# One fused attention and expert block: three stages of the first block shifted by one group, copies and statistics reordered

## What was changed

In `block_a`, `normed` and `turn_src` of a group stay in step g + 2 but move from its front to its end (`normed` was at the end of step g + 1), and `back_q` and `back_k` move to step g + 3, so there is one step more at the end. ACT's order in a step is now: attention product, the two turned inputs, `evac_bq`, the two small copies, three exponentials, `evac_bk`, the fourth exponential, `normed`, the four copies of turned probabilities, `evac_src`. On DVE `reciprocals` of a group and `shifts` move behind `maximum` of the next step, `stats_in` ahead of `rotate_q`, and the aggregation of the residual's statistics, now a function `moments`, to the end of the step. On GpSimd `rotated` goes behind the first `sums`. One load of the context is issued earlier, and the waits that guard the buffers follow.

```diff
@@ -248,10 +248,11 @@
                          vec[:, V_B1:V_B1 + E * FC].rearrange("p (e c) -> p e c", e=E)).then_inc(tabled, 16)
             sp.wait_ge(fill_rdy, 2)
 
-            load_c(CR)
+            load_c(3)
+            load_c(4)
             for g in range(NG):
-                if g + CR + 1 < NG:
-                    load_c(g + CR + 1)
+                if g + 5 < NG:
+                    load_c(g + 5)
                 if g == 1:
                     sp.wait_ge(w_hi_sb, 16)
                     sp.wait_ge(w_lo_sb, 8)
@@ -367,8 +368,9 @@
             nc.scalar.activation(proj_t[:, :, :], r1[:, :], ACT.Copy).then_inc(vec_sb, 1)
             evac_v(0)
 
-            for g in range(NG + 2):
-                head, front, mid, rear = g < NG, g + 1 < NG, 1 <= g <= NG, 2 <= g
+            for g in range(NG + 3):
+                head, front, mid = g < NG, g + 1 < NG, 1 <= g <= NG
+                turn, back = 2 <= g <= NG + 1, 3 <= g
                 if g == 0:
                     weights_hi(0, r0)
                     weights_hi(1, r1)
@@ -377,21 +379,17 @@
                 if front:
                     evac_x(g + 1)
                     evac_c(g + 1)
-                if rear:
-                    evac_src(g - 2)
                 if g == 0:
                     weights_hi(2, r0)
                     weights_hi(3, r1)
                 if g == 1:
                     weights_hi(8, r0)
+                if back:
+                    evac_bq(g - 3)
                 if mid:
                     evac_rec(g - 1)
                 if head:
                     evac_neg(g)
-                if rear:
-                    evac_bq(g - 2)
-                if 2 <= g <= NG:
-                    evac_bk(g - 2)
                 if g == 0:
                     weights_hi(4, r0)
                     weights_hi(5, r1)
@@ -402,10 +400,16 @@
                     if g == 1:
                         weights_hi(10, r0)
                     exps(g, 1)
+                    exps(g, 2)
+                if 3 <= g <= NG + 1:
+                    evac_bk(g - 3)
+                if head:
+                    exps(g, 3)
+                if turn:
+                    normed(g - 2)
+                if head:
                     evac_probs(g, 0)
-                    exps(g, 2)
                     evac_probs(g, 1)
-                    exps(g, 3)
                     if g == 0:
                         weights_hi(6, r0)
                         weights_hi(7, r1)
@@ -413,6 +417,8 @@
                     if g == 1:
                         weights_hi(11, r0)
                     evac_probs(g, 3)
+                if turn:
+                    evac_src(g - 2)
                 if front:
                     evac_v(g + 1)
                 if g == 1:
@@ -420,8 +426,6 @@
                     weights_hi(13, r0)
                     weights_hi(14, r1)
                     weights_hi(15, r0)
-                if mid:
-                    normed(g - 1)
 
         @block.vector
         def _(dve):
@@ -516,6 +520,8 @@
                 dve.wait_ge(x1_sb, g + 1)
                 for b in range(GB):
                     nc.vector.bn_stats(stats1[:, b, :], x1[:, p, b, 0, :]).then_inc(st1, 1)
+
+            def moments(g):
                 if g >= 1:
                     dve.wait_ge(shift1_s, g)
                 for b in range(GB):
@@ -578,11 +584,17 @@
                     weights_lo(1, r1)
                 if head:
                     maximum(g)
+                if mid:
+                    reciprocals(g - 1)
+                if g >= 2:
+                    shifts(g - 2)
                 if g == 0:
                     weights_lo(2, r0)
                     weights_lo(3, r1)
                 if g + 2 < NG:
                     norm_x(g + 2)
+                if g + 3 < NG:
+                    stats_in(g + 3)
                 if g == 0:
                     weights_lo(4, r0)
                     weights_lo(5, r1)
@@ -596,12 +608,8 @@
                     weights_lo(7, r1)
                 if front:
                     rotate_k(g + 1)
-                if g + 3 < NG:
-                    stats_in(g + 3)
                 if mid:
-                    shifts(g - 1)
-                if head:
-                    reciprocals(g)
+                    moments(g - 1)
             last_back_k()
 
         @block.gpsimd
@@ -664,15 +672,16 @@
             for g in range(NG + 1):
                 if g + 2 < NG:
                     norm_ctx(g + 2)
+                if g < NG:
+                    sums(g, 0)
                 if g + 1 < NG:
                     rotated(g + 1)
                 if g < NG:
-                    sums(g, 0)
                     sums(g, 1)
-                if g >= 1:
-                    rstd_1(g - 1)
                 if g + 3 < NG:
                     rstd_of_inputs(g + 3)
+                if g >= 1:
+                    rstd_1(g - 1)
 
         @block.tensor
         def _(pe):
@@ -781,8 +790,10 @@
                 pe.wait_ge(rect_sb, g + 1)
                 if g == 0:
                     pe.wait_ge(w_hi_sb, 11)
-                if 1 <= g < NG - 1:
-                    pe.wait_ge(rear_sb, 3 * g)
+                if g == 1:
+                    pe.wait_ge(w_hi_sb, 16)
+                if 2 <= g < NG - 1:
+                    pe.wait_ge(rear_sb, 3 * (g - 1))
                 if g + 1 == NG:
                     pe.wait_ge(k_rdy, 3 * NG)
                 for b in range(GB):
@@ -801,7 +812,7 @@
 
             def turn_src(g):
                 pe.wait_ge(src_sb, g * GB + GB)
-                pe.wait_ge(enct_sb, g + 1)
+                pe.wait_ge(enct_sb, min(g + 2, NG))
                 if g == 0:
                     pe.wait_ge(w_hi_sb, 16)
                 if g >= 1:
@@ -864,8 +876,8 @@
                 if front:
                     turn_x(g + 1)
                     turn_c(g + 1)
-                if rear:
-                    turn_src(g - 2)
+                if back:
+                    back_q(g - 3)
                 if g == 0:
                     pe.wait_ge(w_lo_sb, 1)
                     weights(2, r0)
@@ -877,15 +889,11 @@
                     turn_rec(g - 1)
                 if head:
                     turn_neg(g)
-                if rear:
-                    back_q(g - 2)
                 if g == NG:
                     broadcast_rec(g - 1)
                     out_proj(g - 1)
                 if front:
                     front_q(g + 1, wq, f0)
-                if rear:
-                    back_k(g - 2)
                 if g == 0:
                     pe.wait_ge(w_lo_sb, 3)
                     weights(4, r0)
@@ -898,6 +906,8 @@
                     if g == 0:
                         pe.wait_ge(const, 5)
                     fold(g)
+                if back:
+                    back_k(g - 3)
                 if front:
                     pe.wait_ge(neg_sb, g + 1)
                     if g >= 1:
@@ -933,6 +943,9 @@
                     turn_probs(g, 3)
                 if front:
                     mask(g + 1, 2)
+                if turn:
+                    turn_src(g - 2)
+                if front:
                     front_v(g + 1)
                 if g == 1:
                     pe.wait_ge(x1_sb, 1)
```

More of the change, by code:

```diff
@@ L669, in _ @@
                 if g < NG:
-                    sums(g, 0)
                     sums(g, 1)
+                if g + 3 < NG:
+                    rstd_of_inputs(g + 3)
                 if g >= 1:
                     rstd_1(g - 1)
-                if g + 3 < NG:
-                    rstd_of_inputs(g + 3)
         @block.tensor
```

## The program it belongs to

```python
# 32 sequences of 128 tokens, width 128
x = x + _L0_xattn_ref(_layernorm(x), ctx_1024, mask_BxS2_bk0, ...)   # 4 heads of 32, one k and v for all, rope
x = x + _L0_ffn_ref(_layernorm(x), ...)                            # below
...
def _L0_ffn_ref(src, ...):
    qkv = src @ in_proj_w.T + in_proj_b          # attention over the 32 sequences, 16 heads of 8
    ...
    x = _ln(src + attn_out, ln1_g, ln1_b)
    ...                                          # softmax gate, best 2 of 8 experts, relu(tok @ w1) @ w2
    return _ln(x + moe_out, ln2_g, ln2_b)
```

## Where the time went without the edit

| what | us |
|---|---|
| median of three runs (lowest, highest) | 647.17 (643.83, 647.5) |
| the profiled execution: its own time | 640.81 |
| its span in the trace | 638.9 |
| PE busy, of the span | 478.6 |
| ACT busy / DVE busy / POOL busy | 273.4 / 274.6 / 263.2 |
| `scores` begins for groups 3, 4 and 7 | 106.80, 128.07, 170.45 |
| `attend` of the last group begins | 190.50 |
| first work of `block_b` | 216.47 |

### Profiler output for the unedited kernel

The page is one execution under the profiler, slowest core; times in us unless marked ns, Lnnn a source line. Parts: engine busy times, 40 slices in busy tenths (PEclk is TensorE's granted clock), DMA queues, the critical chain, the costliest instruction groups (busy, mean ns, idle before and its releaser), DMA issues.

```text
span 638.9 us, 15987 instructions
## 1 busy us (share of the span) xinstructions
PE 478.6 (75%) x6397; PEld 374.6 (59%) x6397; DVE 274.6 (43%) x1010; ACT 273.4 (43%) x494; POOL 263.2 (41%) x272
## 2 busy tenths in 40 slices
PE   2798999989885588888889874079999999991000
PEld 2666566556553356667667653069999999991000
DVE  5966466454512314635355454212212212232992
ACT  2255555545543455555554530034454454450332
POOL 2354245324421000145433455406556566563453
PEclk9889889889966689988899975579999999996555
DMA  7823996863301200121112211534687766733342
GB/s 212 267 49 122 381 373 228 307 237 139 128 5 34 67 3 3 36 70 45 50 57 61 70 43 56 199 111 131 201 247 209 223 211 198 229 107 110 104 119 61
DMA packets 67934, 87.92 MB, mean 138 GB/s; under 512 B 9134, under 2 KB 40569, under 8 KB 67861
## 3 DMA queue, kind: packets, MB, share of 16 engines
q1 hardware_dynamic: 61380, 77.93, 38.2%
q0 software_dynamic: 4992, 8.54, 4.1%
q10 hardware_dynamic: 1488, 0.43, 0.3%
HBM read 44.18 MB, written 42.94 MB: 136 GB/s over the span
## 4 chain that ended last, share of the span: by engine, by line
PE 44%; issue 6%; POOL 5%; ACT 5%; DVE 3%; DMA 2%; SPq 0%; POOLq 0%; ACTq 0%
PE bank L1805 13%; PE bank L1641 4%; PE bank_s L1663 3%; PE bank_s L1624 3%; POOL sorted_rows L1565 2%; PE bank L1681 2%; PE bank_s L1794 2%; PE bank_s L1796 2%; PE bank_s L1795 2%; PE bank L1794 2%; PE bank_s L1782 2%; PE bank L1796 2%; PE bank L1795 2%; ACT k_bd L1156 2%; PE bank L1688 1%
## 5 line engine op out<-in xcount | busy, mean ns | idle before, releaser
L1584 POOL DMA_INDIRECT expert_rows<-ex,k_bd x92 | 90.9, 988 | 83.7 <-DVE ex L1476 61.8
L1805 PE MATMUL bank<-k_bd,k_all 128*128 128x128 f32 x736 | 86.0, 275 | 0.0
L1805 PEld LDWEIGHTS bank<-k_bd,k_all 128*128 128x128 f32 x736 | 84.1, 192 | 0.1
L1565 POOL DMA_INDIRECT sorted_rows<-x_row,dest x64 | 62.3, 973 | 27.9 <-issue 17.3
L1242 ACT ACTIVATE k_all<-bank_s,k_bd 128x512 f32<-128x512 f32 x46 | 31.6, 688 | 80.9 <-PE bank_s L1796 80.8
L1469 DVE TENSOR_TENSOR x_lo<-bank_s,x_hi 128x512 fp32r<-128x512 f32 x23 | 15.9, 691 | 88.6 <-ACT x_hi L1234 88.6
L1554 POOL TENSOR_TENSOR rstd<-var,neg_half 128x4 f32<-128x4 f32 x8 | 8.3, 1032 | 93.1 <-DVE var L1344 93.1
L1641 PE MATMUL bank<-wv_m,src_all 128*32 128x128 f32 x1024 | 37.1, 286 | 10.9 <-ACT v_bd L1163 7.0
L1309 DVE TENSOR_REDUCE neg_max<-bank_s 128x16 f32<-128x512 f32 x32 | 20.6, 686 | 48.2 <-PE bank_s L1624 48.2
L1163 ACT ACTIVATE v_bd<-bank 128x512 f32<-128x512 f32 x32 | 18.7, 585 | 50.3 <-PE bank L1641 50.3
L1641 PEld LDWEIGHTS bank<-wv_m,src_all 128*32 128x32 f32 x1024 | 28.0, 114 | 17.5 <-ACT v_bd L1163 10.6
(11 more groups left out here) (219 smaller groups left out, 1122.9 us busy)
## 6 DMA issues: line engine op xcount, KB each, us to landing
sorted_rows<-fill SPq DMA_DIRECT2D x6, 3168.0 KB, 12.4
wr<-wtab_r SPq DMA_DIRECT2D x23, 512.0 KB, 4.6
k_bd<-wtab_f SPq DMA_DIRECT2D x23, 322.0 KB, 5.5
k_bd<-sorted_rows SPq DMA_DIRECT2D x23, 264.0 KB, 2.8
residuals<-x SPq DMA_DIRECT2D x8, 512.0 KB, 3.9
q_all<-expert_rows SPq DMA_DIRECT2D x8, 512.0 KB, 3.8
x_t<-in_x SPq DMA_DIRECT2D x8, 256.0 KB, 5.3
c_t<-in_ctx SPq DMA_DIRECT2D x8, 256.0 KB, 5.5
```

The lines of the kernel that those rows point to most:

```text
L1565: nc.gpsimd.indirect_dma_start(xs[:, :], bass.IndirectOffsetOnAxis(dest[:, c, k, q:q + 1], 0), x_row[:, k, c * NQ + q, :], None).then_inc( ...
L1584: nc.gpsimd.indirect_dma_start(y_all[:, :], bass.IndirectOffsetOnAxis(xt[:, j % XB, q, D:D + 1].bitcast(U32), 0), y_sb[:, j % 2, q, :], No ...
L1805: mm = nc.tensor.matmul(bank[:, q * D:(q + 1) * D], hid[:, j % 2, f, q * P:(q + 1) * P], wf[:, j % WB, f * P:(f + 1) * P], start=(f == 0 a ...
```

## Timing with the edit

The edit cost 1.0% of the run time.

| | before | with the change |
|---|---|---|
| median of 20 runs (lowest, highest), us | 642.05 (636.07, 647.5) | 648.79 (643.33, 659.55) |
| the profiled execution, own time / span | 640.81 / 638.9 | 653.83 / 652.0 |
| `attend` of the last group begins | 190.50 | 193.99 |
| first work of `block_b` | 216.47 | 224.61 |
| from there to the end of the span | 422.4 | 427.4 |

The changed kernel is slower: it takes 1.0102 times the time of before, with a 95% interval of 1.0071 to 1.0134. That is 6.5 us of 642. A ratio here compares only the executions within 1.5% of the fastest one of their kernel, so it can differ from the quotient of the medians, which is 1.0105 in this case. The first block ends 8.1 us later, which by itself covers the difference between the two kernels. The second block has the same program.

What follows compares the result with a forecast made beforehand. TensorE's in-order program was taken to bound the first block's steps, stalling on copies in ACT's order. Winning 15 us in the steps and losing 6 at the end gave 9 us off 647: 638 us, range 629 to 647.

Steps and rivals of the forecast that it cites:

- 15 us won in the steps: First block: 11 us from waits gone in steps 3 to 7, plus 4 us from step 2 losing its back products.
- 6 us lost at the end: End of the first block: 10 us more after the last `out_proj`, less about 4 us won ahead of it.
- The likeliest sum: First block: 15 us won in the steps less 6 us at the end, net 9 us of 647, giving 638 us.
- the row maxima start earlier: First-block steps: statistics no longer stand ahead of the row maxima; counted within the 2.2 us of waits taken away.
- the rival at 652 us: Late-group `stats_in` waits for queued input; two steps held some 5 us each, longer end; slower by over 1%: 0.08.
- Waits for `normed`, the turned context and the source copy: TensorE waits per first-block step of 1.03, 0.88 and 0.26 us vanish: 2.2 us a step, 11 us over steps 3 to 7.
- Step 2 without back products: Step 2 of the first block loses two back products of 2.07 us each, 4 us less.
- The end, 22 us from the last `out_proj` to the last copy: First block's end: groups 5 to 7 finish after the last `out_proj`, 22 us instead of 12.3, so 10 us more.
- 4 us were to be won: Ahead of the last `out_proj`: the 3.12 us wait for `normed` goes and one back product stays, about 4 us.

## Afterwards

### Why the prediction was wrong

**The main cause.** DVE runs its program in order, and the change put the statistics of the group three steps ahead (`stats_in`) in front of work on which TensorE waits in the same step: the low parts of a weight in step 0, the scaled attention output in step 3. The inputs of the statistics had not landed, in step 0 the context of group 3, in step 3 the tokens of group 6, whose load stood behind three stores of 2,048 KB and took 15.7 us. In step 0 DVE stood still 4.77 us and TensorE 4.95 us; in step 3, 8.72 and 6.36 us. Steps 0 and 3 grew by 5.7 us each. With `stats_in` alone put back behind `rotate_k`, all else as in the change, the kernel took 0.9851 of the time of before instead of 1.0102, and its first block ended 15.5 us earlier. With `stats_in` alone moved forward in the kernel before, it took 1.0221. The two runs show the cause from both sides. A third shows that the late inputs are what costs: with the context loads of groups 3 and 4 and the token load of group 6 issued earlier and DVE's order left as changed, step 0 fell from 26.9 to 19.3 us, step 3 from 26.7 to 22.3, and the first block ended 13.5 us earlier.

**The step that failed.** The forecast was 638 us, 9 us faster than 647: 15 us won in the steps, 6 us lost at the end. (The 647 was the median of three executions; that of twenty is 642.) The changed kernel took 648.79 us, 6.7 us more than before. The likeliest sum had no term for this wait, which was measured as 11.5 us in two steps. It treated the move of the statistics as a pure gain (the row maxima start earlier) and put the wait for a late input, in which the rival at 652 us consisted, among unlikely cases, with a chance of 0.08 for slower. The rival's mechanism was right: "two steps held up by some 5 us each" were measured as two steps 5.7 us longer. What the rival had not seen is that one of the two is step 0, where the context of group 3 is not there. The trace of before held the sign (SyncE and DVE):

```profile
30.77 2.89 SPq L216 DMA_DIRECT2D c_t<-in_ctx  x2
...
33.79 0.68 DVE L467 TENSOR_TENSOR q_cos<-bank,rope 128x512 f32<-128x512 f32 x1
...
42.43 0.28 DVE L438 BATCH_NORM_STATS2 stats<-x_t 128x6 f32<-128x128 f32 x1
...
89.73 2.12 SPq L216 DMA_DIRECT2D c_t<-in_ctx  x1
```

The first load of the first row, the context of group 3, landed 5.7 us after its issue, at 36.5 us; the rope product of step 0 began at 33.79 us, and `stats_in` at 42.43. Moved ahead of the product, it had to wait.

**The other terms of the sum.** They are best read in the kernel with `stats_in` put back, where that wait is absent. For it the sum of 15 less 6 is 9 us. Its first block is 7.4 us shorter, and the kernel takes 0.9851 of the time of before, 9.6 us of 642.3, or 6.6 us by the medians. The total came out near the forecast, but in part by luck, because two deviations went opposite ways:

- Waits for `normed`, the turned context and the source copy, 2.2 us a step, were taken from one step. Over steps 3 to 6 that makes 8.8 us; measured were 3.1 us (84.7 to 81.6). The waits did go: PE's idle time in these four steps fell from 8.4 to 2.2 us, that is by 6.2. But half of it came back as longer matmuls, PE busy 79.4 us instead of 76.3, at a mean granted clock of 0.88 instead of 0.92. The sum had no term for the clock.
- Step 0 became 3.5 us shorter (21.1 to 17.6), for which the forecast had nothing; 2.8 us of that are shorter matmuls at a granted clock of 0.88 instead of 0.78. No run shows what raised the clock there. It made up for part of the 5.7 us that steps 3 to 6 lacked.
- Step 2 without back products, 4 us: it went from 22.2 to 18.2 us.
- The end, 22 us from the last `out_proj` to the last copy instead of 12.3: measured 21.6 us in the changed kernel. Ahead of it 4 us were to be won: from the last `attend` to the end of the last `out_proj` it was 13.4 us before and 8.7 us after.

**A second miss, in the experiments.** With the statistics alone moved in the kernel before, step 3 was expected not to grow, since the tokens of group 6 would have landed. DVE waited 8.29 us there. The tokens had landed, but `stats_in` also needs the context of group 6, whose load stood behind a 3,168 KB store and a store of the residual and came at 108.9 us. The trace of before shows it as well, in the last row above: issued at 89.73 and landed 10.0 us later, at 99.7, while the instruction behind which `stats_in` was to go had ended at 91.6. By an estimate from these numbers the wait would be 8.1 us with no delay of the stores at all.

**What stays open.** With the loads issued early and `stats_in` at its new place the kernel took 0.9973, and with the same loads and `stats_in` at its old place 0.9813. That is 10 us. By the medians of all executions, each against those of the kernel before timed with it, the two are only 0.004, some 2.4 us, apart, and the first blocks of the two traces 1.9 us. The 0.9813 rests on three of ten executions, so what the place costs once the inputs are there is not settled beyond some 2 us. The separate shares of the reordered GpSimd program, of `moments` and of the order of ACT's copies were not tried, nor why the clock differs from step to step.

### What to carry to other kernels

An engine that runs in order waits for the latest input of anything that is put forward in its program, so before moving work into an idle stretch, compare the landing time of each of its inputs, in the first steps and in those behind large stores above all, with the new start, and not only its length with the length of the stretch. Work for a group several steps ahead is best left behind the work that others wait for. When a bundle of moves comes out slower, put single moves back: here one of them hid a gain of 1.0 to 1.5%. And when a total comes out as forecast, compare the terms too: here one that was 5.7 us too large was in part covered by 3.5 us that nobody had forecast.

### What the runs showed of the hardware

The granted clock fell in a stretch in which TensorE did not wait. Steps 4 and 5 of the changed kernel hold the same TensorE instructions, and both have PE busy nearly throughout, yet one took 18.50 and the other 22.26 us. Step 5 in four windows (PE's busy time, then clock, DMA share, GB/s):

```profile
135.10:141.60 6.50, 6.26 (x110) 1.00 0.82 308
141.60:144.60 3.00, 2.99 (x6) 0.95 0.01 3
144.60:154.00 9.40, 9.40 (x75) 0.50 0.58 208
154.00:157.40 3.40, 3.40 (x26) 0.92 1.04 395
```

From 144.6 to 154.0 us the clock is at 0.50, the lower level of 1.2 GHz. What stands just ahead of it is the second back product, as in step 4, where the clock did not fall; the same matmuls behind it took 1.94 us at the lower level and 1.08 us at the full one in step 4:

```profile
124.23 1.96 PE L832 MATMUL bank<-src_all,proj_t 128*128 128x512 f32 x2
126.12 1.08 PE L708 MATMUL bank<-xn_t,wq_sw 128*32 128x128 f32 x32
...
142.72 1.96 PE L832 MATMUL bank<-src_all,proj_t 128*128 128x512 f32 x2
144.62 1.94 PE L708 MATMUL bank<-xn_t,wq_sw 128*32 128x128 f32 x32
```

Such a fall cost 3.8 us (22.26 less 18.50), more than the waits that the change took out of a step. The Trainium skill, page "TensorE: Matmul & The Clock Gate", Part 1, says that activity releases the throttle. The trace has a fall behind 9.5 us in which the PE rows are busy for 9.25, and none behind the same work in step 4 (116.6 to 126.0 us, busy for 9.15 of 9.4); what set it off in step 5 these rows do not show. In the kernel before, with waits in every step, the clock was 0.92 in steps 3 to 6.
